# One fused attention and feed-forward kernel: token halves after the output product, another division of the last tile's work, and a new order of the instructions

## What was changed

From the output product on, a chunk is handed on by token halves of 256 instead of by feature halves: an output product writes both feature halves of 256 tokens, x1, its high and low part follow by token half, and so do the waits of the jobs behind it. In the last chunk the adapter's first product and its mask are done by half too. In the very last tile (tile 3 of chunk 7) VectorE scales gate and up in two instructions, multiplies them (before: GpSimd), quantises (before: ScalarE) and copies the second half of the transposed tile (before: all on ScalarE), and the down product waits for the halves one by one. Tile 1 of that chunk is quantised by GpSimd (before: ScalarE), and the scale factors of the four last tiles come from VectorE. TensorE gets 13 matmuls whose result is not used, in two batches, between its last transposes. The first `xTf` copy of a chunk waits for both x1 parts. The order of the calls is new on every engine and for the queue of transfers, in the start, the step and the finish.

```diff
+LAST_TAIL = ["out0", "out1", "xa0", "y01", "xa1", "y23", "x1k01", "x1k23"]
+
+LAST_BANK = {"out0": 2, "out1": 0, "xa0": 1, "y01": 2, "xa1": 1, "y23": 0, "x1k01": 1, "x1k23": 2}
...
+        def parted(m, j):
+
+            return final(m) and j == TT - 1
...
-                i = TAIL.index(job)
-                if not final(n) or i == 0:
+                if not final(n) or job == "out0":
+                    i = TAIL.index(job)
                     s, per, c = TAIL_USER[TAIL[i - 1]]
                     wait(pe, s, (n if i >= 1 else n - 1) * per + c)
-                elif i < 3:
-                    s, per, c = HEAD_USER[HEAD[i - 3]]
-                    wait(pe, s, n * per + c)
-                else:
-                    s, per, c = TAIL_USER[TAIL[i - 3]]
-                    wait(pe, s, n * per + c)
+                elif job == "out1":
+                    pe.wait_ge(s_qelu, 2 * n + 2)
+                elif job == "xa0":
+                    pe.wait_ge(s_kv, 2 * n + 2)
+                elif job == "y01":
+                    pe.wait_ge(s_x1f, 2 * n + 1)
+                elif job == "y23":
+                    pe.wait_ge(s_x1f, 2 * n + 2)
...
-            def out_job(n, m):
-                tail_begin(n, f"out{m}")
-                bank = tail_bank(n, f"out{m}")
+            def out_job(n, h):
+                tail_begin(n, f"out{h}")
+                bank = tail_bank(n, f"out{h}")
                 pe.wait_ge(s_attn, 2 * n + 2)
                 if isinstance(n, int) and n == 0:
                     prepared(pe, "WoT")
-                for k in range(KD):
-                    last = mm(bank, WoT[:, k, m * P:(m + 1) * P], attn[:, k, :], k == 0, k == KD - 1)
+                for m in range(KD):
+                    for k in range(KD):
+                        last = mm(bank[:, m * HT:(m + 1) * HT], WoT[:, k, m * P:(m + 1) * P], attn[:, k, half(h)],
+                                  k == 0, k == KD - 1)
                 last.then_inc(tail_ps, 1)
 
...
+            def last_xa_job(n, h):
+                tail_begin(n, f"xa{h}")
+                pe.wait_ge(s_x1T, 2 * n + h + 1)
+                for k in range(KD):
+                    last = mm3(tail_bank(n, f"xa{h}")[:, half(h)], [w[:, k, :] for w in A2T],
+                               [x[:, k, half(h)] for x in x1T], k == 0, k == KD - 1)
+                last.then_inc(tail_ps, 1)
...
                 for k in range(FK):
+                    if parted(m, j) and k == FK // 2:
+                        last.then_inc(hT_ps, 1)
+                        o = ps_front[:, 512:1024].bitcast(F16)
                     last = nc.tensor.transpose(o[:, k * P:(k + 1) * P],
                                                hq[j % 2][:, k * P:(k + 1) * P].bitcast(F16)[:, 0::2], ident16[:])
-                last.then_inc(hT_ps, 1)
+                last.then_inc(last_hT if parted(m, j) else hT_ps, 1)
 
...
+            def keep_busy(count):
+
+                pe.wait_ge(s_gu, TT * (NCH - 1) + 3)
+                for _ in range(count):
+                    mm(ps_gu[:, 512:512 + D], WdT[:, 0, 0:P], WdT[:, 0, :], True, True)
...
-            def x1_high(n, m):
-                act.wait_ge(s_x1f, 2 * n + m + 1)
-                wait(act, tail_ps, tail_done(n - 1, X1T_LAST))
-                copy(x1T[0][:, m, :], x1f[:, m, :]).then_inc(s_x1hi, 1)
+            def x1_high(n, h):
+                act.wait_ge(s_x1f, 2 * n + h + 1)
+                wait(act, tail_ps, tail_done(n - 1, ("y01", "y23")[h]))
+                copy(x1T[0][:, :, half(h)], x1f[:, :, half(h)]).then_inc(s_x1hi, 1)
...
-            def x1_low(n, m):
-                pool.wait_ge(s_x1hi, 2 * n + m + 1)
-                nc.gpsimd.tensor_tensor(x1T[1][:, m, :], x1f[:, m, :], x1T[0][:, m, :].bitcast(F32),
+            def x1_low(n, h):
+                pool.wait_ge(s_x1hi, 2 * n + h + 1)
+                nc.gpsimd.tensor_tensor(x1T[1][:, :, half(h)], x1f[:, :, half(h)], x1T[0][:, :, half(h)].bitcast(F32),
+                                        ALU.subtract).then_inc(s_x1T, 1)
...
+            def last_quantise(m, j):
+                pool.wait_ge(last_hquant, j + 1)
+                pool.wait_ge(hT_ps, m * TT + j - 1 - PE_ROWS)
+                nc.gpsimd.tensor_scalar(hq[j % 2][:, 0:F], gu[:, j, F:F2], hquant[:, j:j + 1], MAGIC, ALU.mult,
+                                        ALU.add).then_inc(last_hq[j], 1)
 
...
-            def x1_full(n, b, m):
-                dve.wait_ge(tail_ps, tail_done(n, f"out{m}"))
-                wait(dve, tail_ps, tail_done(n - 1, "x1k23"))
-                wait(dve, s_x1T, 2 * n)
-                V.tensor_tensor(x1f[:, m, :], tail_bank(n, f"out{m}"), xTf[b][:, m, :], ALU.add).then_inc(s_x1f, 1)
+            def x1_full(n, b, h):
+                dve.wait_ge(tail_ps, tail_done(n, f"out{h}"))
+                wait(dve, tail_ps, tail_done(n - 1, ("x1k01", "x1k23")[h]))
+                wait(dve, s_x1T, 2 * (n - 1) + h + 1)
+                V.tensor_tensor(x1f[:, :, half(h)], tail_bank(n, f"out{h}").rearrange("p (m t) -> p m t", t=HT),
+                                xTf[b][:, :, half(h)], ALU.add).then_inc(s_x1f, 1)
...
+            def last_za_mask(n, h):
+                dve.wait_ge(tail_ps, tail_done(n, f"xa{h}"))
+                dve.wait_ge(tail_ps, tail_done(n - 1, ("y01", "y23")[h]))
+                V.tensor_tensor(zaf[:, half(h)].rearrange("p (c s) -> p c s", s=S),
+                                tail_bank(n, f"xa{h}")[:, half(h)].rearrange("p (c s) -> p c s", s=S),
+                                mask2[:, bass.ds(n * BPC + h * BPC // 2, BPC // 2)].unsqueeze(2).to_broadcast(
+                                    [ER2, BPC // 2, S]), ALU.mult).then_inc(s_zaf, 1)
...
+            def last_gate(m, j):
+                i = m * TT + j
+                dve.wait_ge(gu_ps, i + 1)
+                dve.wait_ge(s_hq, i - 3)
+                V.tensor_tensor(gu[:, j, 0:F], sw_b[:, 0:F], gu_bank(m, j)[:, 0:F], ALU.mult).then_inc(s_gate, 1)
+
+            def last_up(m, j):
+                i = m * TT + j
+                dve.wait_ge(gu_ps, i + 1)
+                dve.wait_ge(s_hq, i - 3)
+                V.tensor_tensor(gu[:, j, F:F2], sw_b[:, F:F2], gu_bank(m, j)[:, F:F2], ALU.mult).then_inc(s_gu, 1)
...
+            def last_hidden(m, j):
+                dve.wait_ge(s_sil, m * TT + j + 1)
+                dve.wait_ge(s_gu, m * TT + j + 1)
+                V.tensor_tensor(gu[:, j, F:F2], gu[:, j, F:F2], gu[:, j, 0:F], ALU.mult).then_inc(last_hid, 1)
...
+            def last_factor(m, j):
+                dve.wait_ge(s_hstat, 6 * m + 3 * j + 3)
+                dve.wait_ge(s_hq, TT * (m - 1) + j + 1)
+                V.tensor_scalar(hquant[:, j:j + 1], hrecip[:, j:j + 1], QMAX, None, ALU.mult).then_inc(last_hquant, 1)
+
+            def last_quantise(m, j):
+                dve.wait_ge(last_hquant, j + 1)
+                dve.wait_ge(hT_ps, m * TT + j - 1 - PE_ROWS)
+                V.tensor_scalar(hq[j % 2][:, 0:F], gu[:, j, F:F2], hquant[:, j:j + 1], MAGIC, ALU.mult,
+                                ALU.add).then_inc(last_hq[j], 1)
+
+            def last_copy(m, j):
+                dve.wait_ge(last_hT, 1)
+                dve.wait_ge(dn_ps, m * TT + j - 1)
+                V.tensor_scalar(hqT[j % 2][:].rearrange("p k c -> p (k c)")[:, FP // 2:FP],
+                                ps_front[:, 512:1024].bitcast(F16)[:, FP // 2:FP], HALF_BIAS, None,
+                                ALU.subtract).then_inc(last_hqT, 1)
...
                 gu_scale(NCH - 1, 0)
+                down_scale(NCH - 2, 0)
                 gu_scale(NCH - 1, 1)
+                gu_scale(NCH - 1, 2)
+                last_max(NCH - 1, 1, 0)
                 down_scale(NCH - 2, 1)
-                gu_scale(NCH - 1, 2)
-                gu_scale(NCH - 1, 3)
-                last_max(NCH - 1, 1, 0)
                 last_floor(NCH - 1, 1, 0)
+                last_gate(NCH - 1, 3)
                 last_recip(NCH - 1, 0)
                 last_max(NCH - 1, 1, 1)
+                last_factor(NCH - 1, 0)
                 last_floor(NCH - 1, 1, 1)
+                down_scale(NCH - 2, 2)
                 last_recip(NCH - 1, 1)
-                down_scale(NCH - 2, 2)
                 last_max(NCH - 1, 1, 2)
+                last_factor(NCH - 1, 1)
                 last_floor(NCH - 1, 1, 2)
+                last_up(NCH - 1, 3)
                 last_recip(NCH - 1, 2)
+                down_scale(NCH - 2, 3)
+                last_factor(NCH - 1, 2)
+                last_hidden(NCH - 1, 3)
                 last_max(NCH - 1, 1, 3)
+                down_scale(NCH - 1, 0)
                 last_floor(NCH - 1, 1, 3)
                 last_recip(NCH - 1, 3)
-                down_scale(NCH - 2, 3)
-                down_scale(NCH - 1, 0)
+                last_factor(NCH - 1, 3)
+                last_quantise(NCH - 1, 3)
                 last_residual(NCH - 1, 1, 0)
                 down_scale(NCH - 1, 1)
+                down_scale(NCH - 1, 2)
```

(103 more changed lines are left out.)

778 lines of the change are left out of this document (375 added, 403 removed).

## The computation

```python
# x: (128, 32, 256) float32, so 4096 tokens of 256 features; D = 256, I = 704
# itok1, itok2: one adapter index per batch row (4 and 7 in use)
base = x @ W_base.T
z    = (x @ Wt.T) @ A[itok1].T                 # rank 16
cond = base + ((z @ B_w[itok1].T) @ Wp.T) * scaling[itok1]
def attn(c):                                    # cumsum along each row's 32 tokens, elementwise
    q, k, v = split(c @ W_qkv.T)
    q, k = elu(q) + 1, elu(k) + 1
    out = q * cumsum(k * v) / (q * cumsum(k) + 1e-9)
    return out @ W_out.T * HD ** -0.5
def quant_dequant(v):                           # per row, symmetric, 127 levels
    s = maximum(max(abs(v)) / 127, 1e-8)
    return clip(round(v / s), -127, 127) * s
x  = x + attn(cond)
y  = x @ W2.T + scalings[itok2] * ((x @ A2[itok2].T) @ Bm2[itok2].T)
gate, up = split(quant_dequant(y) @ quant_dequant(w_gate_up).T)     # 704 each
h  = silu(gate) * up
out = x + quant_dequant(h) @ quant_dequant(w_down).T
```

## Baseline

| what | before |
|---|---|
| median of 3 runs | 307.22 us (306.24 to 308.19) |
| the profiled execution's own time | 308.36 us |
| its span in the profile | 306.2 us |
| TensorE busy (matmul) | 285.4 us, 93% |
| TensorE weight loads | 200.5 us, 65% |
| VectorE busy | 255.9 us, 84% |
| ScalarE busy | 246.2 us, 80% |
| GpSimd busy | 195.8 us, 64% |
| VectorE, one scaled gate and up tile (L1888, 1408 columns) | 1.616 us |
| ScalarE, one quantise of a hidden tile (L982, 704 columns) | 0.968 us |
| x1T low part on GpSimd (L1450, 512 columns), 16 of them | 1.346 us each |

### Its profile

How to read it: one execution, slowest core, us unless ns; L and a number is a source line. 1 busy time by engine, 2 the same in 40 slices (tenths; PEclk the granted TensorE clock), 3 DMA queues, 4 the chain that set the end, 5 groups by cost and what they waited for, 6 DMA issues and landing times. The chain is left out here.

```text
span 306.2 us, 4676 instructions
## 1 busy us (share of the span) xinstructions
PE 285.4 (93%) x1446; PEld 200.5 (65%) x1446; DVE 255.9 (84%) x397; ACT 246.2 (80%) x399; POOL 195.8 (64%) x185
## 2 busy tenths in 40 slices
PE   7999799999998999999999999899999998889955
PEld 4877576687485657864786568666776656448444
DVE  3388959769799889997899789979989999967984
ACT  1554853578789997889998999899899999776894
POOL 1004569953793598567975677727874979876580
PEclk9999989999999999999999999999999999999968
DMA  7954003360500220740217030250112303342212
GB/s 221 335 138 139 1 1 113 93 156 0 71 1 17 43 55 22 186 129 0 54 29 178 0 89 1 60 105 0 26 37 44 69 1 65 70 104 60 57 51 88
DMA packets 48866, 22.27 MB, mean 73 GB/s; under 512 B 36221, under 2 KB 48458, under 8 KB 48842
## 3 DMA queue, kind: packets, MB, share of 16 engines
q1 hardware_dynamic: 48762, 21.91, 28.8%
q10 hardware_dynamic: 80, 0.07, 0.1%
HBM read 9.84 MB, written 4.20 MB: 46 GB/s over the span
## 5 line engine op out<-in xcount | busy, mean ns | idle before, releaser
L1455 POOL TENSOR_TENSOR shared<-shared 128x704 f32<-128x704 f32 x32 | 57.6, 1810 | 11.3 <-ACT shared L1092 11.1
L1888 DVE TENSOR_TENSOR shared<-sw_b,ps_gu 128x1408 f32<-128x1408 f32 x30 | 48.5, 1616 | 7.8 <-PE ps_gu L470 6.3
L470 PE MATMUL ps_front<-xT_hi,Wc_hi 128*128 128x512 f32 x96 | 43.9, 458 | 0.4 <-DVE qphi L1811 0.2
L470 PE MATMUL ps_gu<-W1T,shared 128*128 128x512 bf16 x180 | 40.7, 362 | 2.4 <-DMA shared<-yw 1.4
L1446 POOL TENSOR_TENSOR attn<-rcp,num 128x512 f32<-128x512 f32 x16 | 22.8, 1429 | 30.0 <-DVE rcp L1839 29.9
L470 PE MATMUL ps_front<-xT_hi,Wc_lo 128*128 128x512 f32 x96 | 37.9, 395 | 0.0
L470 PE MATMUL ps_front<-xT_lo,Wc_hi 128*128 128x512 f32 x96 | 37.9, 394 | 0.0
L470 PEld LDWEIGHTS ps_gu<-W1T,shared 128*128 128x128 bf16 x180 | 16.0, 97 | 26.5 <-issue 9.2
L1439 POOL TENSOR_TENSOR num<-qphi,kvsum 128x512 f32<-128x512 f32 x16 | 22.0, 1373 | 14.0 <-DVE kvsum L1828 14.0
L982 ACT ACTIVATE shared<-shared,magic,hquant 128x704 f32<-128x704 f32 x32 | 30.5, 968 | 0.3
L470 PE MATMUL ps_front<-attn,WoT 128*128 128x512 f32 x64 | 30.3, 598 | 0.1
(11 more groups left out here) (194 smaller groups left out, 761.6 us busy)
## 6 DMA issues: line engine op xcount, KB each, us to landing
x_in<-in_x_dram SPq DMA_DIRECT2D x8, 512.0 KB, 4.9
out_dram<-shared SPq DMA_DIRECT2D x32, 128.0 KB, 1.9
shared<-in_L_ffn_w_gate_up_dram SPq DMA_DIRECT2D x1, 1408.0 KB, 8.5
shared<-in_L_attn_W_qkv_dram SPq DMA_DIRECT2D x3, 256.0 KB, 4.7
shared<-in_L_ffn_w_down_dram SPq DMA_DIRECT2D x1, 704.0 KB, 9.6
sw_b<-scale_dram SPq DMA_DIRECT2D x1, 704.0 KB, 3.8
shared<-hw SPq DMA_TRANSPOSE x24, 2.8
shared<-in_L_cond_Wt_dram SPq DMA_DIRECT2D x1, 256.0 KB, 3.4
```

The source lines that it names most:

```text
L470: return nc.tensor.matmul(o, lhsT, rhs, start=start, stop=stop)
L1455: nc.gpsimd.tensor_tensor(gu[:, j, F:F2], gu[:, j, F:F2], gu[:, j, 0:F], ALU.mult).then_inc(s_hid, 1)
L1888: V.tensor_tensor(gu[:, j, :], sw_b[:], gu_bank(m, j)[:, 0:F2], ALU.mult).then_inc(s_gu, 1)
```

## On the chip

New time over old: 0.9926, so faster.

| | before | after |
|---|---|---|
| median | 307.16 us (22 runs, 305.51 to 311.22) | 304.75 us (22 runs, 303.79 to 307.23) |
| ratio to before | | 0.9926, 95% interval 0.9908 to 0.9944 |
| profiled execution's own time, its span | 308.36 us, 306.2 us | 306.25 us, 304.5 us |
| TensorE busy, weight loads | 285.4 us, 200.5 us | 282.3 us, 212.0 us |
| VectorE, ScalarE, GpSimd busy | 255.9, 246.2, 195.8 us | 259.9, 241.1, 196.3 us |

The kernel became 0.74% faster, 2.4 us in the medians.

What follows compares the result with a forecast made beforehand. TensorE was taken to bound the middle, with the gain in the finish: 307.2 + 1 (narrow matmuls) - 1.3 (token halves) - 0.5 (last tile) - 0.3 (clock) - 1.5 (order) = 304.6 us, within 301.0 to 308.5.

Steps and rivals of the forecast that it cites:

- token halves: Finish, last chunk: y's first part waits for one low part, so gate and up products and all behind come 1.3 us earlier.
- new order: Order of calls on all engines: 1.5 us gained, estimated with little behind it from TensorE's idle time outside the middle.
- narrow output matmuls: Output product, twice the matmuls at half width: 10 us by busy time, counted as 1 us real cost over eight chunks.
- the unused matmuls: Near the end: they may lift the granted clock of 0.68, worth 0.3 us at most.
- the largest chance: Whole kernel: faster by over 1%, chance 0.45; within 1% had 0.38, slower by over 1% 0.17.
- The last tile: Finish, quantise to down product: 3.30 us becomes about 2.1, a gain of 1.2, of which 0.5 is left.
- VectorE's longer sequence: Last tile: VectorE's sequence up to the quantise gets about 1 us longer and gives back most of the gain.
- the way to the other side: Output product: narrower matmuls expose weight loads at a third of 10 us, kernel 310.5 us; slower by over 1%, 0.17.

## Looking back

### Why the prediction was right in its sum and wrong in several of its parts

The prediction said 304.6 us and the kernel took 304.75. That the sum came out so near is luck, for two errors cancel. The prediction gave 1.8 us, net, to token halves, new order and narrow output matmuls; together they measured 0.5 us. It gave 0.8 us to the new last tiles with the unused matmuls; they measured 1.7 to 2.8 us. Its chances did not fit its sum either: 304.6 is 0.85% below 307.2, but the largest chance, 0.45, stood on more than 1% faster, and the measured 0.74% lies in the class that had 0.38.

**The main cause.** The gain comes from the way the last four tiles are worked. Put alone into the old kernel (old order ahead, feature halves kept) this part gave a ratio of 0.9910 (0.9874 to 0.9945, six executions), and 0.9917 (0.9888 to 0.9945) without the 13 unused matmuls; the whole change gave 0.9926. Taken out of the changed kernel, it left 306.94 us, 0.9982 (0.9957 to 1.0008) of the kernel before. So it is worth some 1.7 us (0.9982 - 0.9926, of 307, and by the two intervals about 1 us either way) to 2.8 us (1 - 0.9910), and most or all of the measured 2.4. This part is a group: another division of the work between the engines, another order of the calls in the last tiles and, in the 2.8 us but not in the 1.7 us, another order of the last stores. No run took it apart; what is said below of its pieces is read from single profiles.

| one profiled execution each, us | granted clock, 294 to 300 us | last quantise to last down product | first scale of the last chunk to last down product | first scale to end of span |
|---|---|---|---|---|
| before | 0.50 | 3.30 | 16.67 | 20.66 |
| before, with narrow output matmuls | 1.00 | 2.61 | 15.98 | 20.14 |
| before, with the unused matmuls | 1.00 | 2.60 | 15.96 | 20.21 |
| before, with the new last tiles | 1.00 | 1.72 | 15.33 | 19.52 |
| the same without the unused matmuls | 1.00 | 1.72 | 15.26 | 19.48 |
| changed kernel | 1.00 | 1.72 | 15.69 | 19.95 |
| changed kernel with the old last tiles | 0.50 | 3.26 | 17.37 | 21.35 |

**The last tile: right mechanism, and by the traces about the right size.** The prediction gave it 1.2 us between the start of the last quantise and the last down product, took 0.7 off for VectorE's longer sequence, and kept 0.5. The 3.30 us became 1.72. But 0.70 of these 1.58 us came with the clock alone (2.60 us with the old division at full clock), and the new division took 0.88. VectorE quantises 704 columns in 0.59 us, not the 0.9 that was assumed and not ScalarE's 0.97, and the transposed tile is copied by ScalarE (0.58) and VectorE (0.35) side by side, where ScalarE alone needed 0.88. VectorE's sequence from the first gate and up scale to the quantise grew by 0.60 us (13.37 to 13.97) in the changed kernel. At equal clock the first scale to the last down product fell by 0.7 us, from 15.97 to 15.33 and 15.26 in the two kernels with the new last tiles alone. The Trainium skill, "VectorE: DVE Perf Modes", "What auto-detection actually checks", says that an operation with a single source in SBUF and its result there may use both read ports for one tensor, while `tensor_tensor` with two fp32 sources may not. The traces agree in kind: the 704-column product of two tensors took 0.88 us on VectorE, the quantise of as many columns 0.59.

**The clock: the term that was too small, and credited to the wrong thing.** The prediction gave the unused matmuls 0.3 us at most, since the last down product ran in 0.83 us. That product came after the clock had returned. In the old kernel's trace the granted clock was 0.50 (that is 1.2 GHz) from 294 to 300 us, after stretches in which TensorE had been busy for 0.53 and 1.15 of 2 us, and the down products in it took 1.48 and 1.44 us and the transposes of a tile 0.85, where at full clock (2.4 GHz) they take 0.82 and 0.50. The transposes of the last tile began 0.84 us after its quantise was done, behind such slow jobs; at full clock, 0.06 us. With the same old division at full clock, first scale to last down product took 15.98 us (narrow output matmuls) and 15.96 us (unused matmuls), against 16.67: 0.7 us less, of which 0.5 was left at the end of the span (20.66 to 20.14 and 20.21). But the unused matmuls were not needed. With the new last tiles and none of them the clock stayed at 1.00 too, and the time was the same.

The executions one by one say that the clock may weigh still more. Of 47 executions of the old kernel in the experiments, 20 had a mean granted clock of 0.983 and a mean span of 305.8 us, and 5 had 1.000 and 303.8 us. At a mean clock of 1.000 the span was 303.1 us (5 executions) with the new last tiles and no unused matmuls, and 302.9 us (8) in the changed kernel. So at equal clock some 0.8 us of the gain are left in the span, and the rest of it goes with the clock. Part of that is not at the end at all: in three profiles with the old order ahead of the last tiles (before, narrow output matmuls, new last tiles with the unused matmuls) the clock also fell to 0.72 in the mean from 36 to 42 us, and the first scale of the last chunk stood at 285.54, 285.86 and 285.08 us; in two others with that order (unused matmuls alone, new last tiles without them) it stayed at 1.00 there, and the scale stood at 284.49 and 283.62. These groups are small and no run set the clock by itself, so the sizes are argued and not shown. With the unused matmuls alone the time changed to 0.9977 (0.9947 to 1.0007), which does not show them either.

**Token halves: the step that failed.** The prediction had the last chunk's gate and up products, and all behind them, start 1.3 us earlier. Halves alone took 308.22 us, 1.0021 (0.9992 to 1.0049). The low part of the first half, 1.27 us, is done earlier, but in TensorE's order the first half's adapter product stands behind a down product that waits for a transfer, and so starts only 0.6 us earlier, counted from the end of the last attention. y's integers then came 0.3 us earlier for the first half and 0.5 us later for the second, which now waits for its own adapter product and mask. Tiles 2 and 3 need that second half. A start that is earlier for half of the tiles does not move a finish that needs all four.

**The new order: 1.5 us that were not found.** The changed kernel with the old last tiles holds the halves, the new order ahead of the last tiles and the new order of the last stores; it was 0.5 us faster than before with an interval from 1.3 faster to 0.2 slower. The prediction had 2.8 us for halves and order, less 1 for the narrow matmuls. In the traces the first scale of the last chunk stands at 284.55 us in the changed kernel and 284.75 in this one, no earlier than in the two profiles of the old order whose clock stayed up (284.49 and 283.62). That the order gains what the halves lose, or that neither does anything, these runs do not tell apart, for the order was never run without the halves. Nor do they tell whether it is the new order that keeps the early clock up: 21 of the 22 executions of the changed kernel had a mean clock of 0.997 or more.

**The narrow output matmuls: right that they are nearly free, and even 1 us was too much.** The prediction counted 1 us in place of the 10 us that the mean durations make, and named 310.5 us as the way to the other side. With them alone the kernel took 307.57 us, 0.9993 (0.9967 to 1.0019), so 0.6 us at most, and the product was busy for 30.4 us against 30.3. The durations of 598 and 382 ns hold a latency that the next matmul overlaps: 64 times 598 ns would be 38.3 us, not 30.3. The Trainium skill, "TensorE: Matmul & The Clock Gate", "Step-by-step: what each phase is for", has a stream of matmuls advance by its columns, with the fixed part hidden; the trace agrees, since halving the columns and doubling the count left the busy time as it was. The additional weight loads (212.0 us in the changed kernel against 200.5) cost nothing that could be measured.

**What stays open.** Read from the profiles, the new last tiles give 0.7 us by their division and 0.5 us by the clock at the end, and 0.3 us lie outside the span (last section): 1.5 us together, where the runs measured 1.7 to 2.8. The rest may be how often the clock fell from 36 to 42 us in the executions compared, which lies some 240 us ahead of the last tiles; no run shows it.

### What to carry to other kernels

At the end of a pipeline with hand-written order, look at the chain of one last tile from engine to engine, and ask for each step which engine does it fastest and whether it can be split over two: here a quantise of 0.59 us took the place of one of 0.97, and two half copies that of a whole one. An earlier first half gains nothing while a second half goes the same way later, or while the engine's fixed order has another job ahead of it. Before a gain at the end is put down to the change there, compare profiles at equal granted clock, over the whole span. Mean durations of pipelined matmuls are not prices: compare the busy time of the group, or of a stretch filled with it. And a sum that comes out right proves none of its terms: here only the parts put in and taken out alone showed that the halves' 1.3 us were not there, and that the 0.8 us for the last tiles and the clock were far too few.

### What the runs showed of the hardware that was not expected

- VectorE's quantise of 128x704 fp32 (multiply, add, one tensor source) took 0.59 us, against 0.97 us on ScalarE, 0.85 us on GpSimd, and 0.88 us for VectorE's product of two tensors of that size.
- The measured time less the profiled span differed by kernel: 2.10 to 2.15 us (medians) in all four kernels that issue the last stores in the old order (6.3 behind 7.0, and 7.1 behind 7.2), 1.80 to 1.87 us in all four that issue them in tile order. No run changed the stores alone, so that they cause these 0.3 us is likely but not shown.
- The mean granted clock varies between executions of one kernel (0.983 to 1.000 before), and the clock near the end between kernels with the same end: with narrow output matmuls, and nothing else changed, it stayed at 1.00 in the profiled execution, where before it was 0.50 from 294 to 300 us.
